# The slot table's tile and one-hot products with the token tile innermost and bf16 operands

## The chip, the cores and the metric

One core of one Trainium2 chip runs the whole layer in one launch. The metric is the device time of the kernel in microseconds, lower is better; a measurement of this kernel tells apart differences of some 2%.

## The reference

The layer takes x of 2 x 1024 tokens with 128 channels and adds to it a causal attention of 16 heads and then a mixture of experts, each behind a layer norm that a conditioning vector scales and shifts. The part that matters here is the mixture of experts. A router picks two of eight experts per token:

```python
logits = jax.nn.relu(xf @ Wr1 + br1) @ Wr2 + br2
gates = jax.nn.softmax(logits, axis=-1)
tg, ti = jax.lax.top_k(gates, K)
tg = jax.nn.softmax(tg / K, axis=-1)
out = jax.nn.silu(xf @ Ws1 + bs1) @ Ws2 + bs2
for e in range(E):
    h = jax.nn.silu(xf @ We1[e] + be1[e]) @ We2[e] + be2[e]
    w = jnp.sum(tg * (ti == e), axis=-1)
    out = out + w[:, None] * h
```

With 2048 tokens in xf, K = 2 and E = 8 there are 4096 pairs of token and expert.

## The kernel before, in words

Every engine has its own stream of instructions, written out by hand, and semaphores between them. The first two thirds are the attention, in an order that a planner function writes. The change touches what comes behind it, from about 320 us on.

Tokens stand as 16 tiles (NT) of 128 partitions. The router's logits and the choice of two experts are made for all of them at once on DVE. The pairs are then sorted by expert into slots: each expert gets as many tiles of 128 slots as it needs, at most 39 tiles in all (ROUTED). For each pair DVE works out a position: a slot number, counted with a prefix sum that TensorE makes. From it come a tile number (posa, the position over 128) and a place in the tile (posb, the position modulo 128), for each of the two choices k and each token tile n.

What the tile loop needs is the inverse: for each slot, the token in it. The kernel makes it with matmuls, the slot table. On DVE, `tiled` (L1060) compares every tile number with 0 to 38, 2 x 16 x 39 values in each partition; `tiledn` (L1064) multiplies it with knum, which numbers the choice and the token tile; ACT makes `tiledp` (L757), its product with the number of the partition. `onehot` (L1067, once per choice) compares posb with 0 to 127, 16 x 128 values. TensorE (L1480) then sums over the 32 pairs of k and n: the weights are one onehot tile of 128 x 128, the columns are the 39 of tiledp and the 39 of tiledn, 78 in one matmul, all into one accumulator. In all of these the axes run n outside and the slot or tile number inside, and `onehot`, `tiled`, `tiledp` and `tiledn` are bf16, while `num`, `posa`, `posb` and `knum` are f32.

Around these on DVE: five small instructions make posb and posa (L1055 to L1059); behind the one-hot products come four that find the expert of each tile (L1071 to L1075); then `shared_out(0)` (L1086, L1089), which takes the first quarter of the shared expert out of its accumulator and so waits for TensorE's `down(0)` (L1414, L1416); then the sum of TensorE is turned into `inv`, the token of each slot (L1094 to L1097), and `goal`, the row to which its result goes (L1098, L1100). After that DVE copies weights for the first tiles (L1118, L1125) and comes to `shared_out(1)`, which waits for `down(1)`.

TensorE's order there: `down(0)`, the 32 matmuls of the table (waiting for tiledp, tiledn and each of the two onehot products), `down(1)`, and then the tile loop.

POOL waits for inv and then issues the loop's indirect DMAs: for each of the 39 tiles a gather of its 128 rows (L583), at most eight ahead of TensorE's use, and, nine tiles later (YLAG), the scatter of the tile's results to memory (L590). Per tile, TensorE turns the rows (L1490), multiplies with the first weights of the tile's expert (L1499), ACT applies the bias and silu (L766), TensorE multiplies with the second weights (L1512), and ACT copies the result out (`y_copy`, L781); pieces of the shared expert lie between. When all scatters have landed, SP loads the results back by token, and ACT and DVE add them up and store the output.

POOL's constants, `num`, `knum` and the rest, are made near the start (L515 to L535), between its part of the split of the queries and its first work for the attention (L557, L541).

Of the kernel before, what the change touches and what calls it, by code (L numbers as in the profile page):

```python
# [13 lines left out]
ALU = mybir.AluOpType  # L14
ACT = mybir.ActivationFunctionType
AX_X = mybir.AxisListType.X
F32 = mybir.dt.float32
BF16 = mybir.dt.bfloat16
# [3 lines left out]
P = 128  # L22
# [110 lines left out]
def adaln_layer(nc, x, cT, wmod, wdqT, wdkvT, wuq, wuk, wuv, wo, wr1, br1, wr2, br2,  # L133
# [3 lines left out]
    NT = B * S // P  # L137
# [14 lines left out]
    ROUTED = (2 * TOK + NE * (P - 1)) // P  # L152
# [7 lines left out]
    with ExitStack() as ctx:  # L160
        def sb(name, shape, dt):
            return ctx.enter_context(nc.sbuf_tensor(name, shape, dt))

        def sem(name):
# [6 lines left out]
        aux = mx[:, 1:3, :]  # L171
# [61 lines left out]
        weights = S3[:, 0:2, :, :].rearrange("p s a n -> p (s a n)").bitcast(F32).rearrange("p (e n) -> p e n", e=NE)  # L233
        free = parts[:, :, :, :].rearrange("p a b n -> p (a b n)")
        yk = free[:, 0:4 * NT * C].bitcast(F32).rearrange("p (n k c) -> p n k c", k=2, c=C)
        onehot = free[:, 8192:8192 + 2 * NT * P].rearrange("p (k n b) -> p k n b", k=2, n=NT)
        late = S3[:, 2, :, :].rearrange("p a n -> p (a n)").bitcast(F32)
        acc = late[:, 0:NT * C].rearrange("p (n c) -> p n c", c=C)
        yst = late[:, 2048:2048 + ROWS * C].rearrange("p (n c) -> p n c", c=C)
# [4 lines left out]
        rows = free[:, 0:2 * NT * C].bitcast(F32).rearrange("p (n c) -> p n c", n=NT)  # L244
        TW = 2 * NT * ROUTED
        tiled, tiledp, tiledn = (free[:, 4096 + TW * k:4096 + TW * (k + 1)].rearrange(
            "p (k n a) -> p k n a", k=2, n=NT) for k in range(3))
        tiledpn = free[:, 4096 + TW:4096 + 3 * TW].rearrange("p (q k n a) -> p q k n a", q=2, k=2, n=NT)
        wcur = vb[:, :, :, :, :].rearrange("p a j h c -> p a (j h c)")
        hid = pr[:, 4, 0:2, :]  # L250
        h2T = hT
# [15 lines left out]
        lower = sb("lower", [P, NE, NE], F32)  # L267
        num = sb("num", [P, P], F32)
        pnum = sb("pnum", [P, 1], F32)
        posa = sb("posa", [P, 2, NT], F32)  # L270
        posm = sb("posm", [P, 2, NT], I32)
        posb = sb("posb", [P, 2, NT], F32)
        invn = sb("invn", [P, ROUTED], F32)
        inv = sb("inv", [P, ROUTED], I32)
        spare = pr[:, 2, :, :]
# [10 lines left out]
        posf = sb("posf", [P, 2, NT], F32)  # L286
        posi = sb("posi", [P, 2, NT], I32)
# [2 lines left out]
        nowhere = sb("nowhere", [P, ROUTED], F32)  # L290
        unused = sb("unused", [P, ROUTED], F32)
        goal = sb("goal", [P, ROUTED], I32)
        knum = sb("knum", [P, 2, NT], F32)
        bcur = sb("bcur", [P, FREE, NF], F32)
        turned = sb("turned", [P, 2], F32)
        sh_up = sb("sh_up", [P, FF], F32)
# [21 lines left out]
        s = {n: sem(n) for n in names}  # L318
# [147 lines left out]
        def _(pool):  # L466
            link = [0]

            def chained(ins):

                link[0] += 1
                ins.then_inc(s["chain_p"], 1)
                pool.wait_ge(s["chain_p"], link[0])
# [39 lines left out]
            for n in range(4):  # L513
# [14 lines left out]
                              allow_small_or_imprecise_dtypes=True))  # L528
            chained(pool.iota(num[:, :], pattern=[[1, P]], base=0, channel_multiplier=0,
                              allow_small_or_imprecise_dtypes=True))  # L530
            chained(pool.iota(pnum[:, :], pattern=[[0, 1]], base=0, channel_multiplier=2 * NT,
                              allow_small_or_imprecise_dtypes=True))
            chained(pool.iota(knum[:, :, :], pattern=[[1, 2], [2, NT]], base=1, channel_multiplier=0,
# [71 lines left out]
        def _(act):  # L605
# [148 lines left out]
            for g in range(4):  # L754
                wt_out(g)
            act.wait_ge(s["tiled_ready"], 1)
            act.activation(tiledp.rearrange("p k n a -> p (k n a)"), tiled.rearrange("p k n a -> p (k n a)"), ACT.Copy,  # L757
                           scale=pnum[:, 0:1]).then_inc(s["tiledp_ready"], 1)

            def silu_tile(i):  # L760
# [39 lines left out]
        def _(dve):  # L800
            link = [0]

            def chained(ins):

                link[0] += 1
                ins.then_inc(s["chain_v"], 1)
                dve.wait_ge(s["chain_v"], link[0])
# [243 lines left out]
            for k in range(2):  # L1051
# [2 lines left out]

            chained(dve.tensor_copy(posi[:, :, :], posf[:, :, :]))  # L1055
            chained(dve.tensor_scalar(posm[:, :, :], posi[:, :, :], P - 1, None, ALU.bitwise_and))
            chained(dve.tensor_copy(posb[:, :, :], posm[:, :, :]))
            chained(dve.tensor_tensor(posa[:, :, :], posf[:, :, :], posb[:, :, :], ALU.subtract))
            chained(dve.tensor_scalar(posa[:, :, :], posa[:, :, :], 1.0 / P, None, ALU.mult))  # L1059
            dve.tensor_tensor(tiled, num[:, 0:ROUTED].unsqueeze(1).unsqueeze(1).broadcast_to([P, 2, NT, ROUTED]),  # L1060
                              posa[:, :, :].unsqueeze(3).broadcast_to([P, 2, NT, ROUTED]),
                              ALU.is_equal).then_inc(s["tiled_ready"], 1)
            dve.wait_ge(s["tiled_ready"], 1)
            dve.tensor_tensor(tiledn, tiled, knum[:, :, :].unsqueeze(3).broadcast_to([P, 2, NT, ROUTED]),  # L1064
                              ALU.mult).then_inc(s["tiledn_ready"], 1)
            for k in range(2):
                dve.tensor_tensor(onehot[:, k], num[:, :].unsqueeze(1).broadcast_to([P, NT, P]),  # L1067
                                  posb[:, k, :].unsqueeze(2).broadcast_to([P, NT, P]),
                                  ALU.is_equal).then_inc(s["onehot_ready"], 1)

            chained(dve.tensor_tensor(past, num[:, 0:ROUTED].unsqueeze(2).broadcast_to([P, ROUTED, NE]),  # L1071
# [90 lines left out]
        def _(pe):  # L1162
# [313 lines left out]
            for k in range(2):  # L1476

                pe.wait_ge(s["onehot_ready"], k + 1)
                for n in range(NT):
                    ins = pe.matmul(aux[:, 1, 0:2 * ROUTED].rearrange("p (q a) -> p q a", q=2), onehot[:, k, n, :],  # L1480
                                    tiledpn[:, :, k, n, :], start=(k == 0 and n == 0), stop=(k == 1 and n == NT - 1))
            ins.then_inc(s["inv_sum"], 1)
            down(1)
            def turn_rows(i):
# [76 lines left out]
```

## Time and profile before

| what | value |
|---|---|
| median of 3 runs | 481.98 us (480.32 to 489.1) |
| the profiled execution: its time | 482.8 us |
| its span, first to last instruction | 481.1 us |
| mean granted TensorE clock | 0.925 |
| PE busy | 419.2 us, 87% |
| DVE busy | 330.0 us, 69% |
| ACT busy | 270.6 us, 56% |
| POOL busy | 119.5 us, 25% |

The profile is one execution. Engines: PE is TensorE's matmuls, PEld its loads of weights, DVE is VectorE, ACT is ScalarE, POOL is GpSimd, SP issues DMAs. Times run in us from the start of the span. In a timeline, a row is a start, a length, an engine, a line of the kernel, an operation, out<-in with the operand's shape, and in brackets the idle time of the engine before it and what released it; several instructions of one form in sequence are one row with a count. "Issue" as a releaser means that the engine waited for nothing that the profile shows.

### The profile page before, as it was taken

To read this page: it belongs to the slowest core of one execution; us is meant where nothing else is said; L and a number is where in the kernel's file an instruction comes from. 1 tells how busy PE (TensorE), PEld (TensorE's weight loads), DVE (VectorE), ACT (ScalarE), POOL (GpSimd) and SP (SyncE) were. 2 spreads that over 40 slices of the span, in tenths; PEclk is the share of its full clock that TensorE was granted. 3 is DMA by queue.
4 is the path that set the end of the run, shared out by engine and by line. 5 is a ranking of instruction groups with operands and counts; after the bars stand their busy time and mean duration, and the time that the engine had idled before them with its cause. 6 is when DMAs were issued, how large, how long until landed. Compare 5 with 4: busy or idle time off the path is not lost.

```text
span 481.1 us, 8852 instructions
## 1 busy us (share of the span) xinstructions
PE 419.2 (87%) x2914; PEld 235.2 (49%) x2914; DVE 330.0 (69%) x1137; ACT 270.6 (56%) x607; POOL 119.5 (25%) x191
## 2 busy tenths in 40 slices
PE   5658999989999999999999989749898999999900
PEld 3332333543434434444344332626487999999900
DVE  5678887888888888888888800297885445444607
ACT  3361167557676676666766777424705755654622
POOL 2160033100100101001010000100027777777720
PEclk9775599999999999999999999977999999999965
DMA  5334030034110301202000065002001111112243
GB/s 140 99 116 127 35 78 25 2 98 135 41 63 1 78 26 31 71 1 77 26 2 2 1 204 149 0 0 89 0 7 50 50 55 49 54 49 51 53 169 114
DMA packets 20874, 29.08 MB, mean 60 GB/s; under 512 B 3828, under 2 KB 15333, under 8 KB 20197
## 3 DMA queue, kind: packets, MB, share of 16 engines
q1 hardware_dynamic: 17901, 23.01, 15.9%
q0 software_dynamic: 2496, 5.12, 3.9%
q8 instruction: 23, 0.38, 0.3%
q10 hardware_dynamic: 432, 0.39, 0.3%
q14 instruction: 22, 0.18, 0.1%
HBM read 20.44 MB, written 7.80 MB: 59 GB/s over the span
## 4 chain that ended last, share of the span: by engine, by line
PE 75%; DVE 11%; ACT 5%; DMA 4%; issue 3%; SPq 1%; POOL 0%; POOLq 0%; ACTq 0%; DVEq 0%
PE oacc L1302 16%; PE sc L1282 14%; PE mx L1253 10%; PE sc L1499 7%; PE oacc L1512 7%; PE sc L1287 3%; PE sc L1403 3%; PE mx L1311 2%; ACT osb L695 2%; PE mx L1416 2%; DVE mxp L926 2%; DMA S<-q_parts 1%; DVE masked L922 1%; PE mx L1187 1%; PE oacc L1376 1%
## 5 line engine op out<-in xcount | busy, mean ns | idle before, releaser
L687 ACT ACTIVATE pr<-sc 128x512 f32<-128x512 f32 (+1 forms) x304 | 159.9, 576 | 96.3 <-PE sc L1287 60.6
L922 DVE CUSTOM_DVE_ANT_0 masked<-mx,later 128x128 f32<-128x128 f32 (+3 forms) x256 | 112.2, 487 | 21.4 <-PE mx L1253 19.7
L1253 PE MATMUL mx<-S 72*128 72x512 bf16 (+3 forms) x384 | 116.6, 349 | 8.4 <-DMA S<-q_parts 5.1
L1282 PE MATMUL sc<-S 75*128 75x512 bf16 (+3 forms) x384 | 112.6, 333 | 1.1 <-ACT pr L687 0.8
L926 DVE TENSOR_REDUCE mxp<-mx 128x1 f32<-128x512 f32 x128 | 81.8, 684 | 12.5 <-PE mx L1253 12.5
L1302 PE MATMUL oacc<-pr,vb 128*32 128x512 f32 (+3 forms) x768 | 82.3, 502 | 0.0
L1282 PEld LDWEIGHTS sc<-S 75*128 75x128 bf16 x384 | 35.3, 98 | 76.0 <-ACT pr L687 58.2
L766 ACT ACTIVATE pr<-sc,bcur 128x128 f32<-128x128 f32 x156 | 44.5, 369 | 39.1 <-PE sc L1499 39.1
L1253 PEld LDWEIGHTS mx<-S 72*128 72x128 bf16 x384 | 36.1, 101 | 42.6 <-DVE mxp L922 10.0
L583 POOL DMA_INDIRECT pr<-hidden_rows,inv x39 | 39.7, 1018 | 66.2 <-DVE inv L1097 54.6
L541 POOL CAST neg<-negm 128x16 bf16<-128x16 f32 x16 | 3.1, 196 | 190.0 <-DVE negm L935 190.0
L1287 PE MATMUL sc<-after,identb 128*128 128x128 bf16 (+2 forms) x176 | 43.7, 248 | 0.0
L590 POOL DMA_INDIRECT token_results<-S,goal x39 | 40.3, 1033 | 11.9 <-issue 9.8
L1499 PE MATMUL sc<-S,vb 128*128 128x128 f32 x312 | 41.5, 276 | 0.6 <-issue 0.3
L1512 PE MATMUL oacc<-vb,pr 128*128 128x128 f32 x312 | 41.4, 276 | 0.6 <-ACT pr L766 0.6
L1512 PEld LDWEIGHTS oacc<-vb,pr 128*128 128x128 f32 x312 | 38.6, 192 | 4.8 <-issue 3.8
L1499 PEld LDWEIGHTS sc<-S,vb 128*128 128x128 f32 x312 | 37.9, 192 | 1.2 <-issue 0.5
L1118 DVE COPY vb<-S 128x512 f32 x39 | 18.0, 460 | 19.2 <-issue 18.3
L1107 DVE COPY S<-mx 128x128 f32<-128x128 f32 x39 | 11.2, 290 | 27.0 <-PE mx L1490 26.8
L1302 PEld LDWEIGHTS oacc<-pr,vb 128*32 128x32 f32 x768 | 15.4, 108 | 27.0 <-ACT pr L687 15.8
L922 DVE DVE_READ_ACCUMULATOR2_ANT mxp<- 128x1 f32 x256 | 21.2, 83 | 0.0
L1287 PEld LDWEIGHTS sc<-after,identb 128*128 128x128 bf16 x176 | 17.5, 100 | 7.4 <-issue 1.5
(233 smaller groups left out, 432.4 us busy)
## 6 DMA issues: line engine op xcount, KB each, us to landing
S<-q_parts SPq DMA_DIRECT2D x48, 96.0 KB
S<-k_parts SPq DMA_DIRECT2D x21, 192.0 KB
S<-in_we SPq DMA_DIRECT2D x1, 2048.0 KB, 9.4
S<-in_we SPq DMA_DIRECT2D x4, 512.0 KB, 10.2
parts<-token_results SPq DMA_DIRECT2D x4, 512.0 KB, 5.6
x_sb<-in_x SPq DMA_DIRECT2D x4, 256.0 KB, 4.0
hidden_rows<-parts SPq DMA_DIRECT2D x1, 1024.0 KB, 3.8
out_y<-attn SPq DMA_DIRECT2D x4, 256.0 KB, 2.3
```

The costliest lines, as they stand in the source:

```text
L583: pool.indirect_dma_start(xrow[:, i % FREE, :], None, hd, bass.IndirectOffsetOnAxis(ap=inv[:, i:i + 1], axis=0)).then_inc(rows_in[i % FREE ...
L590: pool.indirect_dma_start(yd, bass.IndirectOffsetOnAxis(ap=goal[:, i:i + 1], axis=0), yst[:, i % ROWS, :], None).then_inc(y_stored[i % ROW ...
L687: act.activation(pr[:, group % NBUF, h:h + n, at:at + w], src, ACT.Exp, scale=float(DK) ** -0.5).then_inc(s["exp_done"], 1)
L766: ins = act.activation(hid[:, i % 2, P * f:P * f + P], sc[:, i % 2, P * f:P * f + P], ACT.Silu, bias=bcur[:, i % FREE, f:f + 1])
L922: ins = dve.tensor_tensor_reduce(masked[:, d % 2, w * m:w * m + w], mx[:, a % RING, w * m:w * m + w], later[:, HALF - w:HALF], 1.0, LOWEST ...
L926: ins = dve.tensor_reduce(mxp[:, c, place, h:h + n, i - 4 * c], mx[:, a % RING, 0:n * w].rearrange("p (h n) -> p h n", h=n), AX_X, ALU.max)
L1253: ins = pe.matmul(dst[:, w * m:w * m + w], S3[0:CROSS, r3, 1, q:q + P], S3[0:CROSS, r3, 0, kk:kk + w], start=(m == 0), stop=True, skip_gro ...
L1282: ins = pe.matmul(dst[:, w * m:w * m + w], S3[0:CROSS + 3, r3, 0, kk:kk + P], S3[0:CROSS + 3, r3, 1, q:q + w], start=(m == 0), stop=True, ...
L1287: ins = pe.matmul(dst[:, 0:n * w].rearrange("p (h n) -> p h n", h=n)[:, :, 0:P], identb[:, :], after[:, 0:n, :], start=False, stop=True, s ...
L1302: ins = pe.matmul(oacc[VW * h:VW * h + VW, c, at:HALF], vb[:, t % 2, j, h, :], pr[:, group % NBUF, h, at:HALF], start=(j == 0), stop=(j == ...
L1499: ins = pe.matmul(sc[:, i % 2, P * f:P * f + P], wcur[:, i % 2, P * f:P * f + P], xTg[:, i % 2, :], start=True, stop=True)
L1512: ins = pe.matmul(oacc[:, i % 2, 0:P], hid[:, i % 2, P * f:P * f + P], wcur[:, i % 2, FF + C * f:FF + C * f + C], start=(f == 0), stop=(f ...
```

## The change

The token tile becomes the innermost axis of `onehot`, `tiled`, `tiledp` and `tiledn`. posa, posb and knum become bf16. A new constant, `column`, holds the numbers 0 to 127 each repeated 16 times, in bf16 (4 KB per partition), made by one more iota on POOL; it takes the place of `num`, which was broadcast along the token tiles. So all operands of the six products are 2-byte elements with a step of one along the innermost axis, and posa, posb and knum are repeated along an outer axis. The tile product and its multiple are split in two, one per choice. posa comes from a shift by 7 instead of a subtraction and a scaling. TensorE reads the same values at a step of 16 elements.

```diff
-        onehot = free[:, 8192:8192 + 2 * NT * P].rearrange("p (k n b) -> p k n b", k=2, n=NT)
+        onehot = free[:, 8192:8192 + 2 * NT * P].rearrange("p (k b n) -> p k b n", k=2, n=NT)
...
-            "p (k n a) -> p k n a", k=2, n=NT) for k in range(3))
-        tiledpn = free[:, 4096 + TW:4096 + 3 * TW].rearrange("p (q k n a) -> p q k n a", q=2, k=2, n=NT)
+            "p (k a n) -> p k a n", k=2, n=NT) for k in range(3))
+        tiledpn = free[:, 4096 + TW:4096 + 3 * TW].rearrange("p (q k a n) -> p q k a n", q=2, k=2, n=NT)
...
-        posa = sb("posa", [P, 2, NT], F32)
+        posa = sb("posa", [P, 2, NT], BF16)
         posm = sb("posm", [P, 2, NT], I32)
-        posb = sb("posb", [P, 2, NT], F32)
+        posb = sb("posb", [P, 2, NT], BF16)
+        column = sb("column", [P, P, NT], BF16)
...
-        knum = sb("knum", [P, 2, NT], F32)
+        knum = sb("knum", [P, 2, NT], BF16)
...
+            chained(pool.iota(column[:, :, :], pattern=[[1, P], [0, NT]], base=0, channel_multiplier=0,
+                              allow_small_or_imprecise_dtypes=True))
...
-            act.activation(tiledp.rearrange("p k n a -> p (k n a)"), tiled.rearrange("p k n a -> p (k n a)"), ACT.Copy,
+            act.activation(tiledp.rearrange("p k a n -> p (k a n)"), tiled.rearrange("p k a n -> p (k a n)"), ACT.Copy,
                            scale=pnum[:, 0:1]).then_inc(s["tiledp_ready"], 1)
...
             chained(dve.tensor_scalar(posm[:, :, :], posi[:, :, :], P - 1, None, ALU.bitwise_and))
+            chained(dve.tensor_scalar(posi[:, :, :], posi[:, :, :], 7, None, ALU.arith_shift_right))
+            chained(dve.tensor_copy(posa[:, :, :], posi[:, :, :]))
             chained(dve.tensor_copy(posb[:, :, :], posm[:, :, :]))
-            chained(dve.tensor_tensor(posa[:, :, :], posf[:, :, :], posb[:, :, :], ALU.subtract))
-            chained(dve.tensor_scalar(posa[:, :, :], posa[:, :, :], 1.0 / P, None, ALU.mult))
-            dve.tensor_tensor(tiled, num[:, 0:ROUTED].unsqueeze(1).unsqueeze(1).broadcast_to([P, 2, NT, ROUTED]),
-                              posa[:, :, :].unsqueeze(3).broadcast_to([P, 2, NT, ROUTED]),
-                              ALU.is_equal).then_inc(s["tiled_ready"], 1)
+            for k in range(2):
+                ins = dve.tensor_tensor(tiled[:, k], column[:, 0:ROUTED, :],
+                                        posa[:, k, :].unsqueeze(1).broadcast_to([P, ROUTED, NT]), ALU.is_equal)
+            ins.then_inc(s["tiled_ready"], 1)
             dve.wait_ge(s["tiled_ready"], 1)
-            dve.tensor_tensor(tiledn, tiled, knum[:, :, :].unsqueeze(3).broadcast_to([P, 2, NT, ROUTED]),
-                              ALU.mult).then_inc(s["tiledn_ready"], 1)
             for k in range(2):
-                dve.tensor_tensor(onehot[:, k], num[:, :].unsqueeze(1).broadcast_to([P, NT, P]),
-                                  posb[:, k, :].unsqueeze(2).broadcast_to([P, NT, P]),
+                ins = dve.tensor_tensor(tiledn[:, k], tiled[:, k], knum[:, k, :].unsqueeze(1).broadcast_to([P, ROUTED, NT]),
+                                        ALU.mult)
+            ins.then_inc(s["tiledn_ready"], 1)
+            for k in range(2):
+                dve.tensor_tensor(onehot[:, k], column[:, :, :], posb[:, k, :].unsqueeze(1).broadcast_to([P, P, NT]),
                                   ALU.is_equal).then_inc(s["onehot_ready"], 1)
...
-                    ins = pe.matmul(aux[:, 1, 0:2 * ROUTED].rearrange("p (q a) -> p q a", q=2), onehot[:, k, n, :],
-                                    tiledpn[:, :, k, n, :], start=(k == 0 and n == 0), stop=(k == 1 and n == NT - 1))
+                    ins = pe.matmul(aux[:, 1, 0:2 * ROUTED].rearrange("p (q a) -> p q a", q=2), onehot[:, k, :, n],
+                                    tiledpn[:, :, k, :, n], start=(k == 0 and n == 0), stop=(k == 1 and n == NT - 1))
```

DVE's stream from the positions to the first instruction behind the one-hot products, before (all products are written into the tensor `parts`, in which they lie):

```order
L1055 CAST posi<-posf 128x32
L1056 TENSOR_SCALAR posm<-posi 128x32
L1057 CAST posb<-posm 128x32
L1058 TENSOR_TENSOR posa<-posf,posb 128x32
L1059 TENSOR_SCALAR posa<-posa 128x32
L1060 TENSOR_TENSOR parts<-num,posa 128x1248
L1064 TENSOR_TENSOR parts<-parts,knum 128x1248
L1067 TENSOR_TENSOR parts<-num,posb 128x2048 x2
L1071 TENSOR_TENSOR pr<-num,ends_e 128x312
```

The same place in the changed kernel, whose lines from here on have numbers higher by 3 to 5:

```order
L1058 CAST posi<-posf 128x32
L1059 TENSOR_SCALAR posm<-posi 128x32
L1060 TENSOR_SCALAR posi<-posi 128x32
L1061 CAST posa<-posi 128x32
L1062 CAST posb<-posm 128x32
L1064 TENSOR_TENSOR parts<-column,posa 128x624 x2
L1069 TENSOR_TENSOR parts<-parts,knum 128x624 x2
L1073 TENSOR_TENSOR parts<-column,posb 128x2048 x2
L1076 TENSOR_TENSOR pr<-num,ends_e 128x312
```

One shift takes the place of the subtraction and one copy that of the scaling; the products stand in the same order, 1248 elements once now as 624 elements twice.

POOL's stream where its constants end and its work for the attention begins, before:

```order
L527 IOTA thr 128x16
L529 IOTA num 128x128
L531 IOTA pnum 128x1
L533 IOTA knum 128x32
L535 IOTA nowhere 128x39
L557 COPY vb<-valt 128x32x8
L541 CAST neg<-negm 128x16
```

And in the changed kernel:

```order
L528 IOTA thr 128x16
L530 IOTA num 128x128
L532 IOTA column 128x2048
L534 IOTA pnum 128x1
L536 IOTA knum 128x32
L538 IOTA nowhere 128x39
L560 COPY vb<-valt 128x32x8
L544 CAST neg<-negm 128x16
```

One iota of 2048 elements per partition is added ahead of pnum, knum, nowhere and the copy of the first values; nothing else moves. On TensorE the order stays, with 32 matmuls of 78 columns between `down(0)` and `down(1)`.

## Rows read from the trace of the kernel before

**Rows 1.** The chain that ended last, by engine (part 4 of the page)

```profile
PE 75%; DVE 11%; ACT 5%; DMA 4%; issue 3%; SPq 1%; POOL 0%; POOLq 0%; ACTq 0%; DVEq 0%
```

**Rows 2.** Waits on POOL from 357 to 462 us: us in total, times, longest

```profile
POOL token_results L590 <- issue: 9.8, 32, 0.3
POOL pr L583 <- issue: 8.2, 27, 0.3
POOL pr L583 <- PE mx L1490: 3.3, 11, 0.3
POOL token_results L590 <- ACT S L781: 2.1, 7, 0.3
```

**Rows 3.** Timeline of ACT and POOL at the end of the loop: start us, us, engine

```profile
457.41 0.28 ACT L781 ACTIVATE S<-oacc 128x128 f32<-128x128 f32 x1 [1.08 <-PE oacc L1512]
...
460.23 0.96 POOL L590 DMA_INDIRECT token_results<-S,goal  x1 [0.30 <-issue]
```

**Rows 4.** Timeline from the tile product to the first gather

```profile
346.64 1.46 DVE L1060 TENSOR_TENSOR parts<-num,posa 128x1248 bf16<-128x1248 f32 x1
348.13 1.33 ACT L757 ACTIVATE parts<-parts,pnum 128x1248 bf16<-128x1248 bf16 x1 [1.42 <-DVE parts L1060]
349.51 4.49 DVE L1067 TENSOR_TENSOR parts<-num,posb 128x2048 bf16<-128x2048 f32 x2
351.68 1.16 PE L1416 MATMUL oacc<-sh_dn,pr 128*128 128x128 f32 x8
352.68 0.74 PE L1480 MATMUL mx<-parts 128*128 128x78 bf16 x16
353.91 0.48 DVE L1071 TENSOR_TENSOR pr<-num,ends_e 128x312 f32<-128x312 f32 x1
354.05 0.76 PE L1480 MATMUL mx<-parts 128*128 128x78 bf16 x16 [0.63 <-DVE parts L1067]
355.25 0.68 DVE L1086 TENSOR_TENSOR S<-oacc,gB 128x512 f32<-128x512 f32 x1
356.58 0.19 DVE L1094 COPY invn<-mx 128x39 f32<-128x39 f32 x1
357.25 0.18 DVE L1097 TENSOR_SCALAR inv<-sloti 128x39 int32<-128x39 int32 x1
357.74 1.14 POOL L583 DMA_INDIRECT pr<-hidden_rows,inv  x1 [54.59 <-DVE inv L1097]
```

**Rows 5.** DVE's products (busy us, mean ns), its f32 copy and POOL's gathers (min/median/max ns)

```profile
L1067 DVE TENSOR_TENSOR parts<-num,posb 128x2048 bf16<-128x2048 f32 x2 | 4.5, 2284 | 0.0
L1060 DVE TENSOR_TENSOR parts<-num,posa 128x1248 bf16<-128x1248 f32 x1 | 1.5, 1458 | 0.0
...
L1118 DVE COPY vb<-S x39: 426/428/659, 358.7 to 453.2; 128x512 f32 x39
...
L583 POOL DMA_INDIRECT pr<-hidden_rows,inv x39: 941/969/1209, 357.7 to 447.2; - x39
```

**Rows 6.** TensorE: one of the 32 sums, and one f32 piece of the loop's chain

```profile
L1480 PE MATMUL mx<-parts x32: 197/198/209, 352.7 to 354.6; 128*128 128x78 bf16 x32
...
452.30 0.89 PE sc L1499 x8
```

**Rows 7.** Early timeline of POOL, and TensorE's first turn of its result

```profile
30.47 0.14 POOL L527 IOTA thr<- 128x16 f32 x1
30.68 0.24 POOL L529 IOTA num<- 128x128 f32 x1
31.68 0.39 POOL L557 COPY vb<-valt 128x256 f32<-128x256 f32 x1
34.84 0.20 POOL L541 CAST neg<-negm 128x16 bf16<-128x16 f32 x1 [2.77 <-DVE negm L935]
...
39.47 0.27 PE L1262 MATMUL mx<-identb,neg 128*48 128x128 bf16 x1
```

## The prediction

> **What bounds the kernel now.** I read the chain that ended last first. It gives TensorE 75% of the span and GpSimd (POOL) 0% [rows 1], so at first sight the end moves with TensorE. I did not leave it there, because the change sits at the hand-over from the routing to the tile loop, and the question is who sets the pace of that loop. The waits of POOL say otherwise. Of the 39 gathers (L583) only the first really waits, for DVE's inv [rows 4]. The other 38 (27 + 11), and all 39 scatters (L590, 32 + 7), have 0.3 us of idle time ahead of them and never more, whatever is named as the releaser [rows 2]. A queue with the same gap ahead of each instruction isn't waiting, it is issuing. So POOL works without a pause from its first gather at 357.74 to the end of its last scatter at 460.23 + 0.96 = 461.19 us: 78 instructions in 103.45 us, 1.33 us each. The last y_copy on ACT, which is TensorE's last word in the loop, ends at 457.41 + 0.28 = 457.69, and the scatter of that tile starts only 2.54 us later [rows 3]. POOL's queue ends the loop, and the loop ends as much earlier as POOL starts earlier, as long as that stays under about 2.2 us plus what TensorE gains itself (2.54 less the 0.31 from the end of inv at 357.43 to POOL's start [rows 4]). The stores and the last stage come behind and only shift.
>
> Now the stage ahead, row by row [rows 4]. DVE makes the tile product (L1060), its multiple (L1064) and the two one-hot products (L1067), 346.64 to 353.91. Then it makes the expert of each tile (L1071 to L1075), then shared_out(0) (L1086, L1089) from 355.25, and only then, at 356.58, the four instructions that end in inv. TensorE ends down(0) at 351.68 + 1.16 = 352.84, sums the first sixteen one-hot tiles, waits 0.63 us for the second product, and has the sum at 354.05 + 0.76 = 354.81. DVE picks that sum up 1.77 us later. So DVE's own queue sets POOL's start today, not TensorE.
>
> **The change, part by part.** *Small instructions.* Five before (convert, mask, copy, subtract, scale), five after (convert, mask, shift, two copies), each on 32 elements per partition: no cost either way.
>
> *The six products on DVE.* Before, one column takes (2284 - 1458) / (2048 - 1248) = 1.03 ns and an instruction 170 ns on top [rows 5]. The trace has no product of two 2-byte operands with step one, as L1064 still has an f32 factor, so I bound its rate: 1.03 ns per column at one end. At the other stands the f32 copy L1118, 512 columns in 428 ns, that is (428 - 170) / 512 = 0.50 ns. I take the second, since after the change nothing wide is left in any of the three operands. Tile products and multiples: 4 x (624 x 0.50 + 170) = 1.93 us. One-hot: 2 x (2048 x 0.50 + 170) = 2.39 us. With some 0.02 us between them they take 4.4 us instead of 7.27 (346.64 to 353.91), and DVE is through at 351.08. L1071 to L1075 take 1.34 us (353.91 to 355.25), so DVE stands at shared_out(0) at 352.42, where it was at 355.25. There it now waits, for down(0): 352.84 and 0.05 us for the hand-over, as between DVE's last product (349.51 + 4.49) and TensorE's 354.05. From 352.89 it needs 1.33 us (355.25 to 356.58) and is free at 354.22.
>
> The Trainium skill, "VectorE: DVE Perf Modes", section "The perf-mode tier table", has tensor_tensor with bf16 operands in SBUF at 1224 ns for 2048 elements and 2293 ns with f32. The second agrees with 2284 here, and no run so far shows the first. By it the one-hot pair takes 2.45 us and DVE still stands at shared_out(0) ahead of down(0).
>
> *The weights and columns that TensorE reads.* This is the price of the edit. With the token tile innermost, the 128 weights of a one-hot tile and the 78 columns of its matmul lie 16 elements apart, 32 bytes, instead of side by side. There are 32 such matmuls. Today their pitch is (0.74 - 0.20) / 15 = 0.036 us, a single one lasting 0.198 us [rows 4, 6]. No row has a strided operand, so I bound the pitch: 0.036 us if distance costs nothing; at the other end the slowest stream of 128 weights and columns here, the f32 matmuls of the loop, 0.89 us for 8, 0.111 us each or 0.87 ns per column [rows 6]. Between them stands that same column time on 78 columns: 0.068 us. I take 0.068, because a column far from its neighbour should cost the read more like a wide one than like a packed pair. Below 0.036 nothing can go, as the columns are as many as before.
>
> In the Trainium skill, "Advanced Engine Details and Errata", section "SBUF Cachelines", a line of SBUF holds 16 bytes, and accesses that each fall on another line pay a penalty. That speaks against this edit, as here every column falls on a line of its own. By that rule the first end, 0.036 us and 479.6 us in all, falls away, and no row here shows it yet.
>
> With both one-hot products done before TensorE needs them, its 0.63 us wait goes and the 32 matmuls run in one piece from 352.68. The sum is there at 352.68 + 31 x 0.068 + 0.20 = 354.99 us (354.00 at 0.036; 356.32 at 0.111). DVE starts on it at 355.04, since it has been free from 354.22. POOL starts 1.16 us behind that, as before (356.58 to 357.74): 356.20 instead of 357.74, a gain of 1.54 us. At 0.036 the start of 354.22 decides, and the gain is 357.74 - 355.38 = 2.36. At 0.111 it is 0.21. TensorE itself goes from 354.81 to 354.99, 0.18 us later, and down(1) and the tiles behind it with it. For the last scatter this leaves 2.23 - 0.18 = 2.05 us of room, more than 1.54, so POOL still ends the loop.
>
> *The new iota on POOL*, 2048 elements early on. From 16 to 128 elements an iota grows from 0.14 to 0.24 us [rows 7], 0.9 ns per element, so 2.0 us. POOL ends its set-up at 31.68 + 0.39 = 32.07, then 34.1, and its next work comes at 34.84: hidden. At the 1.5 ns per element of POOL's copy (0.39 us for 256) it is 3.3 us, and the four instructions that begin at 34.84 come 0.5 us late. TensorE takes up what they make at 39.47, 4.6 us behind their start, so that is hidden too. I take 0.
>
> *ACT's tiledp* starts with tiled_ready and takes 1.33 us [rows 4]; it ends by 350, well ahead of 352.68 in either form.
>
> Sum: 482.8 us of the profiled execution (481.1 span and 1.7 around it) - 1.54 = 481.3. The profiled execution is 0.8 above the median of the three runs shown, 481.98, so on that scale I give 480.4.
>
> **The rivals.**
> 1. *Strided reads are free.* The gain is 2.36: 479.6. For it: the matmul is short, and its pitch may hide a slower load of weights. Against it: the pitch, 0.46 ns per column, already leaves nothing to spare.
> 2. *Strided reads are dear, at 0.111 us or near it.* The gain is 0.21: 481.8. It needs weights and columns to slow down together.
> 3. *TensorE is the bound after all*, as the chain has it. Then what counts is TensorE's own 0.18 us: 482.2. Against it: 0.3 us ahead of every instruction of POOL, and 2.54 us between the last y_copy and its scatter.
> 4. *DVE's products stay at one column per 1.03 ns.* The operands may miss the faster path, as the position is repeated along an outer axis. Then the split only adds two instructions of 170 ns, 0.34 us, and shared_out(0), inv and POOL's start all come that much later: 482.3, slower than before. It decides from the point where the six products together take more than 7.27 us.
> 5. *POOL's instructions get longer where they fall beside DVE's copies.* Gathers last from 0.94 to 1.21 us [rows 5]. If a start at another phase makes one in ten of the 78 longer by 0.25 us, that is 2 us back or forth in the worst case; I count 0.5 us either way, inside the range.
>
> **How the numbers follow.** Forecast (pitch around 0.068, gain 1 to 2 us) 0.42; rival 1 0.25; rival 2 0.15; rival 3 0.08; rival 4 0.10. Likeliest 480.4, with its own range 479.6 to 481.4. The whole range runs from rival 1 less 0.8 for POOL's phase and the scatter of runs, 478.8, to rival 4 plus 0.6, 482.9. Every case lies within 2.4 us of before, a quarter of the 2% (9.6 us) that a measurement of this kernel can tell from no change: faster by over 2% 0.02, within 2% 0.97, slower 0.01.
>
> **What would show it.** Right: one-hot products at some 1.2 us and tile products at 0.48; no idle time on TensorE ahead of the 32 matmuls; their pitch between 0.06 and 0.08 us; DVE idle ahead of shared_out(0); first gather at about 356.2; still 0.3 us ahead of each POOL instruction. Wrong: a pitch at 0.036 or past 0.1 (size only); a gather or scatter that really waits, which would hand the loop to TensorE; products of 2.28 us; an end that does not follow POOL's start.

## The result, and the profile after

The changed kernel takes 489.86 us (median, 488.09 to 496.68) against 481.69 us for the kernel before, measured beside it. The ratio is 1.0159 [1.0122, 1.0195], so it is slower by 7.7 us, clear of no change but under 2%. Ratios compare only executions in the faster of two states that the chip shows, while medians take in all of them, so the two can part. The forecast was 480.4 us, its range 478.8 to 482.9: time and sign are wrong. The profiled execution took 488.73 us, of which the span is 487.0.

The stretch that the prediction worked through, after the change (timeline of all engines; it answers [rows 4]):

```profile
343.10 0.88 DVE L1064 TENSOR_TENSOR parts<-column,posa 128x624 bf16<-128x624 bf16 x2
...
344.81 2.35 DVE L1073 TENSOR_TENSOR parts<-column,posb 128x2048 bf16<-128x2048 bf16 x2
...
346.29 1.32 ACT L760 ACTIVATE parts<-parts,pnum 128x1248 bf16<-128x1248 bf16 x1
...
351.35 1.16 PE L1421 MATMUL oacc<-sh_dn,pr 128*128 128x128 f32 x8
352.23 4.72 PEld L1485 LDWEIGHTS mx<-parts 128*128 128x128 bf16 x32
352.34 4.93 PE L1485 MATMUL mx<-parts 128*128 128x78 bf16 x32
352.54 0.69 DVE L1091 TENSOR_TENSOR S<-oacc,gB 128x512 f32<-128x512 f32 x1 [4.03 <-PE oacc L1421]
...
357.31 0.20 DVE L1099 COPY invn<-mx 128x39 f32<-128x39 f32 x1 [3.35 <-PE mx L1485]
...
357.99 0.18 DVE L1102 TENSOR_SCALAR inv<-sloti 128x39 int32<-128x39 int32 x1
...
358.47 1.14 POOL L586 DMA_INDIRECT pr<-hidden_rows,inv  x1 [56.52 <-DVE inv L1102]
```

DVE is through with its products by 347.1 and then stands 4.03 us idle ahead of `shared_out(0)`. So DVE's queue no longer sets anything here. Most of the 4.03 is no gain of the edit, though: DVE starts its products 352.51 - 343.10 = 9.41 us ahead of the end of `down(0)`, where it was 6.20 before, and this lead differs from run to run (7.0 in d_long below, which has the products of before, 7.7 in e1). But the 32 sums on TensorE, which took 1.50 us in two pieces, now take 4.93, and DVE waits 3.35 us for them. The first gather starts at 358.47 instead of 357.74.

DVE's products, grouped by shape (busy us, mean ns; [rows 5] before):

```profile
L1073 DVE TENSOR_TENSOR parts<-column,posb 128x2048 bf16<-128x2048 bf16 x2 | 2.4, 1219 | 0.0
...
L1064 DVE TENSOR_TENSOR parts<-column,posa 128x624 bf16<-128x624 bf16 x2 | 0.9, 480 | 0.0
L1069 DVE TENSOR_TENSOR parts<-parts,knum 128x624 bf16<-128x624 bf16 x2 | 0.9, 480 | 0.0
```

The 32 sums by line (min/median/max ns, first and last start; [rows 6] before had 197/198/209 for the matmul):

```profile
L1485 PEld LDWEIGHTS mx<-parts x32: 143/147/151, 352.2 to 356.8; 128*128 128x128 bf16 x32
L1485 PE MATMUL mx<-parts x32: 308/330/335, 352.3 to 356.9; 128*128 128x78 bf16 x32
```

From the first start to the last the pitch is (356.9 - 352.3) / 31 = 0.148 us, 1.9 ns per column. Here and below the pitch is worked out in this way.

Now the granted clock, from the windows of the changed kernel. The columns are the stretch, its length, the busy us of PE, PEld, DVE, ACT and POOL with the number of instructions, then the granted TensorE clock, where 1.00 is 2.4 GHz and 0.50 is 1.2 GHz, and last the DMA engines' busy share and GB/s:

```profile
346.40:352.20 5.80, 5.77 (x39) 4.93 (x40) 2.01 (x5) 1.20 (x1) 0.00 (x0) 1.00 0.00 0
352.20:355.50 3.30, 3.30 (x25) 3.25 (x25) 1.38 (x2) 0.00 (x0) 0.00 (x0) 1.00 0.02 5
355.50:357.20 1.70, 1.70 (x12) 1.43 (x11) 0.00 (x0) 0.00 (x0) 0.00 (x0) 0.59 0.00 0
357.20:368.20 11.00, 11.00 (x43) 9.43 (x42) 2.55 (x11) 0.00 (x0) 7.60 (x8) 0.50 0.14 38
370.00:374.00 4.00, 4.00 (x24) 4.00 (x25) 1.15 (x5) 1.63 (x6) 0.94 (x1) 0.64 0.12 33
```

And of the kernel before, for `down(1)` and the same later stretch:

```profile
354.80:360.80 6.00, 6.00 (x42) 5.04 (x41) 4.22 (x16) 0.00 (x0) 2.46 (x3) 1.00 0.04 11
...
370.00:374.00 4.00, 4.00 (x33) 3.52 (x32) 2.17 (x8) 3.18 (x11) 3.08 (x4) 1.00 0.20 55
```

In the changed kernel PE is busy all the time from 352.2, and yet the clock drops to its lower level while the sums run. A mean of 0.59 in 355.5 to 357.2 means that it fell at about 355.8; 0.64 in 370 to 374 means that it came back at about 372.9. The sums are not slow because of this: those that start ahead of 355.8 are 0.150 us apart, those behind it 0.149 (medians). But the work behind them is slower: `down(1)`, 6.0 us of work at the full clock, takes 11.0 at half. The chain of waits shows the same:

```profile
351.42 1.09 PE oacc L1421 x8
352.51 4.76 PE mx L1485 x32
357.27 0.72 PE oacc L1419 x2
357.99 2.00 PE oacc L1421 x8
```

A piece of eight `down` matmuls takes 2.00 us in this chain, where one of `down(0)`, at the full clock, takes 1.09. TensorE's sum comes 357.27 - 354.81 = 2.46 us later than before, and `down(1)` costs another 5.0, so the tile loop begins some 7.4 us late. What that does to POOL (waits on POOL from 358 to 470; [rows 2] before), and to the end of the loop (timeline; [rows 3] before):

```profile
POOL token_results L593 <- ACT S L784: 11.3, 17, 4.5
POOL pr L586 <- issue: 10.4, 34, 0.3
```

```profile
375.61 1.00 POOL L593 DMA_INDIRECT token_results<-S,goal  x1 [4.52 <-ACT S L784]
...
461.34 0.97 POOL L593 DMA_INDIRECT token_results<-S,goal  x1 [0.90 <-ACT S L784]
```

```profile
465.94 0.28 ACT L784 ACTIVATE S<-oacc 128x128 f32<-128x128 f32 x1 [1.08 <-PE oacc L1517]
```

```profile
466.49 0.97 POOL L593 DMA_INDIRECT token_results<-S,goal  x1 [0.40 <-ACT S L784]
```

Before, no scatter waited more than 0.3 us. Of the seventeen now put down to ACT, twelve still have the 0.3 us with which POOL issues. Five really wait: the first, 4.52 us, as the tile loop began late, and the last four, 0.40 to 0.95. In between POOL goes at its own pace. The last scatter starts 0.27 us behind the end of its y_copy instead of 2.54, so at the end POOL waits for TensorE's results. The last scatter starts 6.26 us later than before (466.49 against 460.23), and the profiled execution is 5.9 us longer.

The page's chain is not much help this time:

```profile
PE 26%; DVE 5%; DMA 1%; ACT 1%; issue 0%; POOL 0%; POOLq 0%; SPq 0%
```

Its shares add up to a third of the span, since it was followed back only to about 319 us; they don't compare with [rows 1].

### The profile page after: what moved, and what is told of

The parts are those of the page before. It is cut to its first block and busy times, and to the rows that moved or that the text cites. A ratio compares the mean times of both kernels' runs of the same rounds, so it can differ in the third digit from the quotient of the medians.

```text
span 487.0 us, 8855 instructions
## 1 busy us (share of the span) xinstructions
PE 427.8 (88%) x2914; PEld 243.7 (50%) x2914; DVE 327.6 (67%) x1139; ACT 270.4 (56%) x607; POOL 121.3 (25%) x192
## 5 line engine op out<-in xcount | busy, mean ns | idle before, releaser
L1504 PE MATMUL sc<-S,vb 128*128 128x128 f32 x312 | 43.2, 283 | 1.6 <-DVE S L1112 1.3
L1504 PEld LDWEIGHTS sc<-S,vb 128*128 128x128 f32 x312 | 39.2, 198 | 2.5 <-DVE S L1112 1.7
```

Source lines behind the costliest of these rows:

```text
L1504: ins = pe.matmul(sc[:, i % 2, P * f:P * f + P], wcur[:, i % 2, P * f:P * f + P], xTg[:, i % 2, :], start=True, stop=True)
```

## The experiments

The theory after the result: TensorE pays for the distance between what it reads, and behind the slow stretch its clock falls. The rivals: something on DVE or POOL costs the time (the types, the iota, the shift); the weights carry it and not the columns; the late sum alone explains all of the 7.7 us and the clock none. Four marks are read from each trace: the pitch of the sums, the granted clock behind them, the time from the end of `down(0)` to the first gather (before 4.90 us, after 5.96), and from there to the last scatter (before 107.39, after 113.98). Starting from `down(0)` leaves out most of what varies from one execution to the next in the router ahead of it, but not DVE's lead, which moves the first gather wherever DVE is late.

**e1_types.** The changed kernel with the old order of axes: bf16, the iota, the shift and the split stay, nothing is read at a step.

```diff
-        onehot = ...rearrange("p (k b n) -> p k b n", k=2, n=NT)
+        onehot = ...rearrange("p (k m b j) -> p k m b j", k=2, b=P, j=1)
+        num16 = sb("num16", [P, P], BF16)
-                ins = pe.matmul(..., onehot[:, k, :, n], tiledpn[:, :, k, :, n], ...)
+                ins = pe.matmul(..., onehot[:, k, n // 1, :, n % 1], tiledpn[:, :, k, n // 1, :, n % 1], ...)
```

> The changed kernel with the old axis order: bf16 operands, the position repeated along the innermost axis, and TensorE reads weights and columns side by side. Theory (the strided reads cost it, directly and through the granted clock that falls behind them): 32 sums at 0.036 us each, clock 1.00 from 346 to 400 us, products on DVE at one column per 1.03 ns (2.28 us for 2048), so 482 to 483 us. Rival A (bf16 types, the added iota of 2.47 us or the shift cost it): 488 to 490 us with the sums at 0.036.

481.14 us, ratio 0.9979 [0.9936, 1.0021]. The sums by line:

```profile
L1488 PE MATMUL mx<-parts x32: 197/198/203, 350.6 to 351.7; 128*128 128x78 bf16 x32
```

This is the pitch of before, 0.036 us, and `down(1)`, 352 to 358 us, runs at the full clock. The clock was expected at 1.00 up to 400 us, and that did not hold:

```profile
358.00:364.00 6.00, 4.73 (x26) 4.48 (x26) 3.13 (x8) 1.67 (x7) 4.48 (x6) 0.72 0.18 48
```

A mean of 0.72 means some 3.4 us at the lower level, from 359.6 on, behind two short pauses of PE (0.47 and 0.81 us) at the start of the tile loop. So a fall in this region does not need slow sums just ahead of it. The one-hot products, whose position is now repeated along the innermost axis, are back at 2284 ns. So types, iota, shift and split cost nothing that can be measured, and that rival falls.

**e2_weights and e3_columns.** One side at a step of 32 bytes, the other packed: `onehot` with the token tile inside and `tiled` without (e2), and the reverse (e3).

```diff
+        onehot = ...rearrange("p (k m b j) -> p k m b j", k=2, b=P, j=16)    # e2; j=1 in e3
+        ... "p (k m a j) -> p k m a j", k=2, a=ROUTED, j=1) ...               # e2; j=16 in e3
```

> Only the weights strided: onehot with the token tile innermost, tiled, tiledp and tiledn with the old order. Theory C (the columns are the slow operand): pitch of the 32 sums at most 0.06 us, clock 1.00, first gather at 355.5 to 356.5 us, 479.5 to 481 us in all. Theory W (the weights are the slow operand): pitch near 0.15 us, clock down to 0.50 behind it, 487 to 490 us.

> Only the columns strided: tiled, tiledp and tiledn with the token tile innermost, onehot with the old order. Theory C: pitch near 0.15 us, clock down to 0.50 behind it, 487 to 490 us. Theory W: pitch at most 0.06 us, clock 1.00, and, as the one-hot products stay at 2.28 us, 481 to 482 us.

e2 took 482.13 us, 0.999 [0.9953, 1.0027]; e3 489.66 us, 1.0146 [1.0084, 1.0209]. The sums of e2 by line:

```profile
L1488 PEld LDWEIGHTS mx<-parts x32: 144/175/178, 353.8 to 355.8; 128*128 128x128 bf16 x32
L1488 PE MATMUL mx<-parts x32: 199/233/239, 353.9 to 355.8; 128*128 128x78 bf16 x32
```

Those of e3:

```profile
L1488 PEld LDWEIGHTS mx<-parts x32: 98/117/128, 354.3 to 358.7; 128*128 128x128 bf16 x32
L1488 PE MATMUL mx<-parts x32: 302/322/324, 354.4 to 358.8; 128*128 128x78 bf16 x32
```

Weights at a step make each load longer, 175 instead of 97 ns, but the loads run beside the matmuls and the pitch is only 0.061 us. Columns at a step give 0.142 us alone, nearly all of the 0.148. The windows of e3:

```profile
358.00:370.00 12.00, 12.00 (x49) 10.08 (x48) 2.56 (x11) 0.00 (x0) 7.55 (x8) 0.50 0.12 35
...
380.00:400.00 20.00, 20.00 (x161) 18.32 (x161) 10.44 (x35) 13.27 (x46) 15.34 (x15) 1.00 0.17 51
```

The clock falls as in the changed kernel, and the time follows. At 32 bytes the columns are the cause.

**d_long.** Does the late sum alone do it? The kernel before, with three dense copies of each sum ahead of it, into an accumulator that nothing reads; so the 32 sums come as late as after the change, but all reads are packed.

```diff
+                    for _ in range(3):
+                        pe.matmul(aux[:, 0, 0:2 * ROUTED]..., onehot[:, k, n, :], tiledpn[:, :, k, n, :], start=True, stop=True)
                     ins = pe.matmul(aux[:, 1, 0:2 * ROUTED]..., onehot[:, k, n, :], tiledpn[:, :, k, n, :], ...)
```

> The kernel before with each of the 32 sums preceded by three copies of its matmul into an unused bank: 128 dense matmuls in some 4.6 us, so the sum is as late as in the changed kernel but TensorE's reads stay side by side. Theory (the fall of the granted clock behind the strided stretch makes most of the loss): clock stays at 1.00, down(1) takes 6 us and not 11, first gather at about 358.5 us, 482.5 to 484 us. Rival B (the late sum alone makes the loss): 487 to 490 us at clock 1.00.

483.59 us, 1.0042 [1.0005, 1.0079]. The windows over the 128 matmuls and over `down(1)`:

```profile
353.80:358.60 4.80, 4.80 (x131) 4.74 (x129) 3.05 (x8) 0.00 (x0) 0.00 (x0) 1.00 0.00 0
358.60:364.60 6.00, 6.00 (x42) 5.10 (x42) 2.55 (x11) 0.00 (x0) 3.93 (x4) 1.00 0.12 34
```

The first gather comes 5.80 us behind `down(0)`, within 0.2 us of the changed kernel's 5.96, but the clock stays up and the last scatter comes at 108.76 us instead of 113.98. By these two ratios a late sum is worth some 2.0 us of the 7.7; the other 5.6 (7.66 less 2.02; 5.2 by the two traces) go with the clock. In this trace no scatter waits more than 0.3 us.

**p2, p4 and p8.** How far apart may the columns lie? Of the token tiles, 2, 4 or 8 are innermost and the rest outermost, so weights and columns are 4, 8 or 16 bytes apart. DVE's operands keep a step of one.

```diff
+        onehot = ...rearrange("p (k m b j) -> p k m b j", k=2, b=P, j=2)     # p2; 4 in p4, 8 in p8
+        dve.tensor_tensor(onehot[:, k], column[:, 0:P, 0:2].unsqueeze(1).broadcast_to([P, 8, P, 2]), ...)
```

> The changed kernel with two token tiles innermost instead of sixteen: weights and columns lie 2 elements (4 bytes) apart. Theory (the price grows with the distance of the columns): pitch of the 32 sums 0.036 to 0.045 us, clock 1.00, one-hot products still 1.22 us, first gather some 2 us earlier behind down(0) than before, 479 to 481 us. Rival (any step off one breaks the read): pitch 0.15 us, clock 0.50 behind it, 488 to 490 us. Third reading: an innermost run of 2 slows DVE back to 2.28 us; then no gain, 481 to 483 us.

> Four token tiles innermost, 8 bytes apart. Theory (distance): pitch 0.036 to 0.06 us, clock 1.00, 479 to 481 us. Rival (any step): pitch 0.15 us, clock 0.50, 488 to 490 us.

> Eight token tiles innermost, 16 bytes apart. Theory (distance, all of it paid once each column has a line of 16 bytes for itself): pitch 0.12 to 0.15 us, clock 0.50 behind it, 487 to 490 us. Rival (price in proportion to the distance): pitch near 0.09 us, clock 1.00, 481 to 483 us.

p2 480.42 us, 0.9989 [0.9942, 1.0035]; p4 483.27 us, 0.9991 [0.9945, 1.0037]; p8 493.8 us, 1.0264 [1.0164, 1.0363]; as p8's four executions lie between 488.02 and 496.96, only that it is slower is taken from them. The sums by line, p2:

```profile
L1485 PE MATMUL mx<-parts x32: 197/203/209, 350.6 to 351.9; 128*128 128x78 bf16 x32
```

p4:

```profile
L1485 PE MATMUL mx<-parts x32: 238/256/261, 355.4 to 357.7; 128*128 128x78 bf16 x32
```

p8:

```profile
L1485 PE MATMUL mx<-parts x32: 307/326/333, 350.9 to 355.4; 128*128 128x78 bf16 x32
```

At 2, 4, 8, 16 and 32 bytes the pitch is 0.036, 0.042, 0.074, 0.145 and 0.148 us. The price rises with the distance and is full at 16 bytes. p4's 0.074 is above what was expected of it. In the Trainium skill, "Advanced Engine Details and Errata", section "SBUF Cachelines", a line of SBUF holds 16 bytes and two hits on it absorb the access time. The first half agrees: from one column per 16 bytes on, nothing gets worse. The second doesn't, for TensorE's reads here: at 8 bytes two columns share 16 bytes, as do two weights, and the pitch has doubled. Weights and columns moved together in p2, p4 and p8, so which of them costs it at 8 bytes is not shown.

In p8 the clock falls, and only at 356.6, behind the last sum; so its pitch is that of the full clock. In p2 and p4 it does not fall there. p2's one-hot products needed 2002 ns, as `column` was then read 2 elements out of every 16 (4 out of 16, in p4, cost nothing: 1220 ns):

```profile
L1073 DVE TENSOR_TENSOR parts<-column,posb 128x2048 bf16<-128x2048 bf16 x2 | 3.9, 2002 | 0.0
```

**p2_small.** That gap undone: p2 with a `column` of 128 x 2, the best form these runs point to.

```diff
-        column = sb("column", [P, P, NT], BF16)
+        column = sb("column", [P, P, 2], BF16)
```

> p2 with the constant column of two numbers each side by side (256 elements instead of 2048), so that DVE reads it without gaps and the added iota is short. Expected if gaps in the constant made p2's one-hot products 2.00 us: 1.22 us here and the tile products 0.48; pitch of the sums 0.036 to 0.045 us, clock 1.00 from the products to the end of the loop, first gather 2.4 to 2.6 us behind the end of down(0) (4.90 before), 479 to 481 us. Rival (DVE is slow with an innermost run of two): 2.00 us again, same time as p2.

480.63 us, 0.9988 [0.9948, 1.0028]. The products are back at 1216 ns. The window over `down(0)` of this profile:

```profile
346.00:356.00 10.00, 10.00 (x45) 8.47 (x45) 4.89 (x11) 1.33 (x1) 0.00 (x0) 0.54 0.01 2
```

Here the clock was low before the sums began, so this fall is not the one under study, and the expected 1.00 did not hold. The mean pitch of this profile mixes both levels; the sums that start behind 356.95, at the full clock, are 0.043 us apart. From `down(0)` to the first gather it takes 2.93 us instead of 4.90 and to the last scatter 105.13 instead of 107.39. These 2 us don't show in the time, whose interval runs from -2.5 to +1.3 us. It is no slower than before, and not shown to be faster.

**e_mix.** Does the clock fall because the strided sums run in one piece? The changed kernel with four groups of eight sums and a quarter of `down(1)` behind each.

```diff
+            for i in range(4):
+                for k, n in [(k, n) for k in range(2) for n in range(NT)][8 * i:8 * i + 8]:
...
+                ins = down_part(1, i, oacc[:, 1, :])
```

> The changed kernel, the 32 strided sums in four groups of 8 with a quarter of down(1) behind each; no work added. The sum comes some 4.5 us later than in the changed kernel. Theory (the clock falls because the strided stretch stands in one piece of 4.9 us): clock 1.00, pitch 0.15 us, a quarter of down(1) 1.5 us, down(1) over at about 363 us, first gather at 362 to 363 us, 486 to 489 us. Rival (the clock falls with the same strided sums whatever stands between, or for a cause outside them): clock 0.50 for 10 us or more, down(1) over at 366 us or later, 490 to 494 us.

490.81 us, 1.019 [1.0113, 1.0267]. Its windows:

```profile
355.40:362.00 6.60, 6.60 (x46) 5.67 (x45) 1.38 (x2) 0.00 (x0) 0.00 (x0) 1.00 0.00 0
362.00:364.00 2.00, 2.00 (x11) 1.74 (x9) 0.00 (x0) 0.00 (x0) 0.00 (x0) 0.61 0.00 0
```

The clock held for about 7 us from the first strided sum instead of 3.5, and then fell all the same. "Because in one piece" falls as an explanation. The kernel also delays the sum to 365.8, so its time says little by itself.

**f_dense.** The opposite way: a dense 512-column matmul (of a constant, into an unread accumulator) behind every second strided sum.

```diff
+                    if n % 2 == 0:
+                        pe.matmul(aux[:, 0, :], identb[:, :], after[...], start=True, stop=True)
```

> The changed kernel with one dense matmul of 512 contiguous bf16 columns into an unused bank behind every second of the 32 strided sums: 16 more matmuls, some 3.4 us of added work. [...] Rival (strided reads bring the clock down whatever stands between): clock 0.50 for 10 us or more, 491 to 494 us.

488.08 us, 1.0106 [1.0045, 1.0168], somewhat more than the 485 to 487 us expected if the clock stays up, and less than the rival's 491 to 494. The windows over the sums and over `down(1)`:

```profile
355.00:363.50 8.50, 8.44 (x51) 6.41 (x52) 1.40 (x3) 0.00 (x0) 0.00 (x0) 1.00 0.00 0
363.50:369.50 6.00, 6.00 (x42) 5.08 (x42) 2.55 (x12) 0.00 (x0) 3.94 (x4) 1.00 0.10 30
```

Work of no use was added, the stretch of the sums went from 4.93 to 8.28 us, and yet the clock stayed up, `down(1)` took 6.0 us, and the last scatter came 2.9 us sooner behind `down(0)` than in the changed kernel (111.05 against 113.98). The times of the two have overlapping intervals; the trace tells them apart.

**d_thin and d_thin6.** Does the clock fall without any step? The kernel before, all reads packed, with three (d_thin) or six (d_thin6) matmuls of a single column ahead of each sum, again into an unread accumulator.

```diff
+                    for _ in range(3):                                        # 6 in d_thin6
+                        pe.matmul(aux[:, 0, 0:1], onehot[:, k, n, :], tiledpn[:, 0, k, n, 0:1], start=True, stop=True)
```

> The kernel before, reads side by side, with three matmuls of one single column (same 128 weights) into an unused bank ahead of each of the 32 sums: TensorE is busy loading weights, few columns pass, nothing is strided. [...] Rival (the strided reading itself brings it down): clock 1.00, 482 to 485 us.

> d_thin with six single-column matmuls ahead of each sum instead of three, since three made a stretch of 3.67 us only: at their 0.026 us, 32 x (0.036 + 6 x 0.026) = 6.1 us, in which fewer columns pass per microsecond than in the changed kernel (2688 in 6.1 us against 2496 in 4.93 us). [...] Rival (the strided reading itself): clock 1.00 throughout, 484 to 487 us.

d_thin took 485.97 us, 1.0039 [0.9994, 1.0085], and its stretch was only 3.7 us; the clock stayed at 1.00 behind it. That is shorter than the stretch of the changed kernel, so it decides nothing. d_thin6 took 492.47 us, 1.0226 [1.0179, 1.0273], within the 490 to 493 us expected if the clock falls; its extra matmuls by line, and its windows:

```profile
L1481 PE MATMUL mx<-parts x192: 163/164/196, 353.8 to 360.2; 128*128 128x1 bf16 x192
```

```profile
352.00:356.00 4.00, 4.00 (x97) 3.75 (x96) 3.90 (x7) 0.00 (x0) 0.00 (x0) 1.00 0.02 4
356.00:358.00 2.00, 2.00 (x77) 2.00 (x75) 1.00 (x2) 0.00 (x0) 0.00 (x0) 0.85 0.05 8
358.00:360.00 2.00, 2.00 (x69) 2.00 (x66) 0.00 (x0) 0.00 (x0) 0.00 (x0) 0.50 0.00 0
360.00:364.00 4.00, 4.00 (x28) 3.25 (x25) 2.25 (x11) 0.00 (x0) 2.00 (x2) 0.50 0.06 16
```

Nothing is strided here, PE has work all the time, and the clock falls as it does behind the strided sums. So the step is not needed for the fall: a stretch of packed one-column matmuls has it too, and f_dense, strided but with dense 512-column matmuls between, does not.

## Why the prediction was wrong

*Right.* The six products of DVE: 1.22 and 0.48 us an instruction, where 1.19 and 0.48 were worked out; the figure that the prediction cites from the Trainium skill, "VectorE: DVE Perf Modes", section "The perf-mode tier table", agrees with this trace (1224 there, 1219 here). DVE ready ahead of `shared_out(0)` and waiting for `down(0)`, though for 4.03 us instead of 0.47, most of it from its earlier start. No wait of TensorE ahead of the sums. And the iota hidden, 2.47 us where 2.0 were estimated; its row and that of POOL's next work for the attention, which started at 34.84 before [rows 7]:

```profile
31.17 2.47 POOL L532 IOTA column<- 128x2048 bf16 x1
...
34.74 0.19 POOL L544 CAST neg<-negm 128x16 bf16<-128x16 f32 x1
```

*Wrong, first: "the weights and columns that TensorE reads".* The pitch was taken as 0.068 us with 0.111 as its upper end; it is 0.148. The upper end was the rate of the dense f32 stream in the loop, and a dense stream, however slow, does not bound a strided one. In place of an earlier start by 1.54 us, POOL got a later one by 0.73. Rival 2 named the mechanism, but at 0.111 us and with weights and columns slowing down together; e2 and e3 show that the columns do it alone.

*Wrong, second: a term is missing.* The prediction took the work behind the sums to shift and keep its length. The granted clock fell behind the slow sums, and `down(1)` went from 6.0 to 11.0 us. The windows of before show 1.00 there, and the prediction has no term for its falling. This is the larger part: 5.6 of the 7.7 us.

*Then the condition gave way.* "POOL ends the loop" was to hold as long as TensorE lost little. The forecast had TensorE 0.18 us later; it was 7.4 later, far over the room of 2.23 us, and the first scatter waited 4.52 us for TensorE's results, one of the prediction's own signs of being wrong. In d_long, with the sum as late and the clock up, no scatter waits. So rival 3's mechanism, TensorE as the bound, came true, though not at its price. Rivals 1 and 4 fall by the rows above (pitch, products); rival 5 was not tried by itself.

*Settled and open.* The runs show the chain from the columns to the slow sums, and from such a stretch to the lower clock: it fell in the changed kernel, e3, p8, e_mix and d_thin6 3.5 to 7.0 us behind the first sum, and in `down(1)` of e1, d_long (packed) and f_dense (strided, with dense 512-column matmuls between) it did not. Each kernel has one trace. That e_mix, with pieces of `down(1)` between, only put it off, why e1's clock fell for 3.4 us in the tile loop and p2_small's ahead of its sums, and what the chip goes by when it lowers the clock, stays open. So does the small gain. p2, p2_small, e1 and e2 get POOL started 1.4 to 2.4 us sooner behind `down(0)`, but e1's one-hot products take as long as before; its 1.4 us are about what DVE's longer lead gives (7.7 us instead of 6.2). Less that lead, an estimated 0.9 us is left for p2 and e2, and none of the four has a time that can be told from before.

## What to carry to other kernels

When a layout is turned to suit DVE, look at who reads the result: here DVE's products gained 3.3 us (7.36 to 4.06 from first start to last end), and TensorE's sums, with columns 32 bytes apart, lost 3.4 (1.50 to 4.93). Keep the columns of a bf16 matmul within 4 bytes of each other and let the weights take the larger step, if one side must: here that cost 0.042 and 0.061 us a matmul instead of 0.148. An inner axis of 2 gave DVE the same rate (p2_small). And where strided or very small matmuls make a slow stretch, look at the granted clock behind it: such a stretch can cost once for itself and once for what follows at half the clock, as a dense one of the same length (d_long) did not.

## What was not expected of the hardware

- A busy TensorE can lose its clock: PE was busy without a gap from 352.2 to 368.2 us, and the granted clock went from 1.00 to 0.50 at about 355.8 and stayed there for some 17 us.
- Adding work can keep the clock: 16 dense 512-column matmuls among the strided sums made their stretch 3.35 us longer and `down(1)` 5.0 us shorter.
- Weights 32 bytes apart load in 175 instead of 97 ns, and that is largely hidden: the pitch goes from 0.036 to 0.061 us.
- DVE's bf16 products of 2048 elements take 1219 ns with an inner run of 16 and 1216 with one of 2, but 2002 where the pairs of one operand lie 32 bytes apart, and 2284 where an operand is repeated along the innermost axis.
